# Gate and up projections of a feed-forward by Strassen's seven block products instead of eight

## The edit

Gate and up of a pair (one unit of 256 features, one block of 512 tokens) are computed as a product of 2 x 2 blocks of features by 2 x 2 blocks of hidden size and tokens, in Winograd's form of Strassen's scheme: seven products (each 12 matmuls of 256 columns, gate and up side by side in a bank) in place of eight. GpSimd forms three sums of weight blocks for gate and for up of a unit, and a difference that replaces one block in place, and four sums of blocks of the normed activations for a block of tokens; these are then taken apart into f16 hi and lo like the rest, seven operands where there were four. VectorE adds the products up, seven additions of 128x512 in a pair, of which each reads a bank, and ScalarE copies the first product out of its bank. The hidden values are then made from f32 tiles in SBUF. A group is now one unit (16 groups), so the down product collects over two chunks of 128 features and is then added to the residual; before, it collected over four.

```diff
-GU = 2
-THIRDS = 3 * GU
+THIRDS = 3
...
+    def sums(self, pool, g, r, c, first):
+        pool.wait_ge(self.s_w32, g * THIRDS + c + 1 + W320)
...
+        pool_.tensor_tensor(s1, a21, a22, ALU.add).then_inc(self.s_s1, 1)
+        pool.wait_ge(self.s_s1, g * 2 + c + 1)
+        pool_.tensor_tensor(s2, s1, a11, ALU.subtract).then_inc(self.s_s2, 1)
+        pool_.tensor_tensor(a21, a11, a21, ALU.subtract)
+        pool.wait_ge(self.s_s2, g * 2 + c + 1)
+        pool_.tensor_tensor(s4, a12, s2, ALU.subtract).then_inc(self.s_sums, 1)
...
-    GROUPS = UNITS // GU
+    GROUPS = UNITS
...
+    A11, A21_S3, A12, A22, S1, S2, S4 = range(7)
+    B11, B21, B22, T1, T3, T2, T4 = range(7)
...
+            nc.vector.scalar_tensor_tensor(out=plain(w_lo, r, c), in0=w32, scalar=GU_FACTOR, in1=plain(w_hi, r, c),
+                                           op0=ALU.mult, op1=ALU.subtract)
+            nc.vector.scalar_tensor_tensor(out=summed(w_lo, r, c), in0=sums32(c), scalar=GU_FACTOR, in1=summed(w_hi, r, c),
+                                           op0=ALU.mult, op1=ALU.subtract).then_inc(s_wlo, 1)
...
             @block.gpsimd
+                def x_sums(q):
+                    pool.wait_ge(norm.s_xn, BT * (q + 1))
+                    b12 = norm.xn[:, 2:4, 0:H]
+                    nc.gpsimd.tensor_tensor(x_operand(T1), b12, x_operand(B11), ALU.subtract).then_inc(s_t1, 1)
+                    nc.gpsimd.tensor_tensor(x_operand(T3), x_operand(B22), b12, ALU.subtract).then_inc(s_t3, 1)
...
+                    if not last:
+                        for c in GATE_UP:
+                            weights.sums(pool, g + 1, 1 - r, c, False)
...
             @block.tensor
+                def product(g, r, tb, first, bank, w, x, done):
...
+                    for c in GATE_UP:
...
+                        for e in range(2):
+                            for w_, x_ in ((w_hi, x_hi), (w_hi, x_lo), (w_lo, x_hi)):
+                                last = nc.tensor.matmul(bank[:, c, :], w_[:, r, c, e, w, :], x_[:, tb, x, e, :],
+                                                        start=(n == 0), stop=(n == 5))
...
+                def pair(g, r, tb, first):
...
+                        pe.wait_ge(s_c12, p)
+                    product(g, r, tb, first, pA, A11, B11, s_p1)
...
+                        pe.wait_ge(s_u3, p)
+                    product(g, r, tb, first, pC, S2, T2, s_p6)
...
+                        pe.wait_ge(s_c21, p)
...
+                    product(g, r, tb, first, pB, A12, B21, s_p2)
...
+                    before(0, (0, 1, 2, 3))
...
+                    pe.wait_ge(s_c11, p + 1)
+                    product(g, r, tb, first, pB, S1, T1, s_p5)
+                    pe.wait_ge(s_q1, p + 1)
+                    product(g, r, tb, first, pA, S4, B22, s_p3)
...
+                    before(1, (0, 1))
...
+                    pe.wait_ge(s_u2, p + 1)
+                    product(g, r, tb, first, pC, A21_S3, T3, s_p7)
...
+                    before(1, (2, 3))
...
+                    pe.wait_ge(s_v, p + 1)
+                    product(g, r, tb, first, pB, A22, T4, s_p4)
...
             @block.scalar
+                def pair(g, r, tb, first, last):
...
+                    act.wait_ge(s_p1, p + 1)
+                    nc.scalar.activation(q1[:], pA[:], ACT.Copy).then_inc(s_q1, 1)
...
+                    act.wait_ge(s_c12, p + 1)
+                    gelu(p, 0)
...
+                    hidden_high(p, tb, 0)
...
+                    if not first and not last and tb in DECODED_AT:
+                        decoded_hi(act, g + 1, 1 - r, DECODED_AT[tb], False)
+                    act.wait_ge(s_c21, p + 1)
+                    gelu(p, 1)
...
+                    hidden_high(p, tb, 1)
...
             @block.vector
+                def pair(g, r, tb, first, last, written):
...
+                    ahead = first and 0 < tb < TB - 1
...
+                    dve.wait_ge(s_q1, p + 1)
+                    dve.wait_ge(s_p6, p + 1)
+                    sum_of(u2[:], pC, q1[:], s_u2)
+                    if ahead:
+                        x_low(tb + 1, 0)
+                    if not start:
+                        hidden_low(p - 1, tb + 1, 1)
+                    dve.wait_ge(s_p2, p + 1)
+                    sum_of(c_block(0, 0), pB, q1[:], s_c11)
...
+                    if ahead:
+                        x_low(tb + 1, 1, 2)
...
+                    if steady:
+                        if tb == 0:
+                            bits(written, h, 0)
+                            values(written)
+                            weights.scaled(rh, 0)
...
+                    dve.wait_ge(s_p5, p + 1)
+                    dve.wait_ge(s_u2, p + 1)
+                    sum_of(v[:], pB, u2[:], s_v)
+                    dve.wait_ge(s_p3, p + 1)
+                    dve.wait_ge(s_v, p + 1)
+                    sum_of(c_block(0, 1), pA, v[:], s_c12)
...
+                    hidden(p, 0)
...
+                    dve.wait_ge(s_p7, p + 1)
+                    sum_of(c_block(1, 1), pC, v[:], s_c22)
+                    sum_of(u3[:], pC, u2[:], s_u3)
+                    hidden_low(p, tb, 0)
...
+                    add_previous(0, 1)
+                    dve.wait_ge(s_p4, p + 1)
+                    dve.wait_ge(s_u3, p + 1)
+                    sum_of(c_block(1, 0), pB, u3[:], s_c21)
+                    add_previous(2, 3)
+                    hidden(p, 1)
...
+                    if ahead:
+                        x_low(tb + 1, 6)
+                    if first and tb < 2:
+                        moments(tb + 2, written)
+                        norm.shifts(dve, tb + 2)
+                    if first and tb in (1, 2):
+                        bits(written, 1, tb - 1)
+                        values(written)
+                        weights.scaled(1, tb - 1)
...
```

More of the change, by code:

```diff
@@ L47 @@
 W_SCALE = 2.0 ** 8
+GU_SCALE = 2.0 ** 6
+F_SCALE = 2.0 ** 9
 HIDDEN_SCALE = 2.0 ** -2
@@ L862, in values, with scaled @@
         return self.nc.vector.tensor_tensor(self.mag[:], self.mag[:], self.sign[:], ALU.bitwise_or)
[L864 to L868, removed]
+    def scaled(self, r, c):
+        self.nc.vector.tensor_tensor(self.w32[:, self.slot(r, c)], self.mag[:].bitcast(F16),
+                                     self.scale[:, c].unsqueeze(1).to_broadcast([P, 2, D]),
                                      ALU.mult).then_inc(self.s_w32, 1)
+    def sums(self, pool, g, r, c, first):
+        pool.wait_ge(self.s_w32, g * THIRDS + c + 1 + W320)
+        if not first:
+            pool.wait_ge(self.s_wlo, (g - 1) * THIRDS + c + 1)
+        a11, a21, a12, a22 = (self.w32[:, self.slot(r, c), :, o * P:(o + 1) * P] for o in range(4))
+        s1, s2, s4 = (self.s32[:, c, :, o, :] for o in range(3))
+        pool_ = self.nc.gpsimd
+        pool_.tensor_tensor(s1, a21, a22, ALU.add).then_inc(self.s_s1, 1)
[4 more added lines that the diff above has]
+        pool_.tensor_tensor(s4, a12, s2, ALU.subtract).then_inc(self.s_sums, 1)
 class Norm:
@@ L1012, in _ @@
                                                 ALU.subtract).then_inc(s_kvlo, 1)
+                    for c in range(FIRST_THIRDS):
+                        weights.sums(pool, 0, 0, c, True)
                 @block.vector
@@ L1154, in feed_forward @@
         ident = tab[:, T_ID:T_ID + P]
[L1156 to L1163, removed]
@@ L1178, in decoded_lo @@
[L1178 to L1186, removed]
@@ L1196, in feed_forward @@
[L1196 to L1208, removed]
+        XSIZE, HSIZE = TB * XOPS * 2 * H, 2 * 2 * TW
@@ L1243, in _, with body @@
+                def body(g, r, first, last):
+                    if first:
+                        x_sums(0)
+                        x_sums(1)
+                        for q in range(2, TB):
+                            norm.reciprocals(pool, q)
+                            x_sums(q)
+                    if not last:
+                        for c in GATE_UP:
+                            weights.sums(pool, g + 1, 1 - r, c, False)
+                over_groups(pool, body)
             @block.tensor
@@ L1244, in _, with transposes @@
             def _(pe):
[L1245 to L1251, removed]
+                def transposes(tb, k):
+                    made = {T1: s_t1, T2: s_t2, T3: s_t3, T4: s_t4}.get(k)
+                    if made is None:
+                        pe.wait_ge(norm.s_xn, BT * (tb + 1))
+                    else:
+                        pe.wait_ge(made, tb + 1)
+                    if tb == 0:
+                        past(pe, s_xlo, k - BT)
+                    elif tb == 1:
+                        pe.wait_ge(s_xlo, XOPS + max(k - BT, 0))
+                    else:
+                        pe.wait_ge(s_xlo, XOPS * tb + k)
+                    for i in range(2):
@@ L1256, in transposes @@
                     last.then_inc(s_tr, 1)
[L1258 to L1261, removed]
+                def product(g, r, tb, first, bank, w, x, done):
                     if first:
```

(213 more changed lines are left out.)

306 lines of the change are left out of this document (167 added, 139 removed).

## The program it belongs to

```python
# x: 2048 tokens (8 x 256) of 512; the layer is attention, a long-convolution mixing, and this:
def ffn(x, gate_W_packed, gate_scales, up_W_packed, up_scales, down_W_packed, down_scales):
    Wg = dequant_nvfp4(gate_W_packed, gate_scales)     # 4096 x 512, 4-bit codes, a scale per 32 values
    Wu = dequant_nvfp4(up_W_packed, up_scales)         # 4096 x 512
    Wd = dequant_nvfp4(down_W_packed, down_scales)     # 512 x 4096
    gate = jnp.einsum('th,nh->tn', xt, Wg)             # xt: 2048 x 512, layer-normed
    up = jnp.einsum('th,nh->tn', xt, Wu)
    gelu = jnp.tanh(0.7978845608028654 * (gate + 0.044715 * gate ** 3)) * gate * 0.5 + gate * 0.5
    inter = gelu * up
    return jnp.einsum('tn,hn->th', inter, Wd)

x = x + attn(layernorm(x)); x = x + mixing(layernorm(x), ctx); x = x + ffn(layernorm(x))
```

## The kernel as it stood

| | before |
|---|---|
| time, median of 3 (lowest to highest) | 1634.01 us (1631.03 to 1639.26) |
| the profiled execution, its span | 1631.57 us, 1629.8 us |
| TensorE matmul busy, granted clock over the span | 1502.8 us (92%), 0.97 |
| VectorE, ScalarE, GpSimd busy | 980.3, 498.4, 329.6 us |
| share of the chain that ended last: gate, up, down matmuls | 20%, 20%, 20% |
| 660 to 800 us (first group): TensorE, VectorE busy | 136.08, 69.98 of 140 us |
| 800 to 1000 us: TensorE, VectorE, ScalarE busy, granted clock | 200.00, 96.87, 41.92 of 200 us, 1.00 |
| GELU of a 128x512 bank, mean | 597 ns |
| decode of a third, besides the rows below: 4 tensor_scalar, 1 or | 419 ns each, 681 ns |
| GpSimd subtraction 128x512 (in the attention), mean | 1197 ns |

### Profiler output for the unedited kernel

The page is one execution under the profiler, slowest core; times in us unless marked ns, Lnnn a source line. Parts: engine busy times, 40 slices in busy tenths (PEclk is TensorE's granted clock), DMA queues, the critical chain, the costliest instruction groups (busy, mean ns, idle before and its releaser), DMA issues.

```text
span 1629.8 us, 21957 instructions
## 1 busy us (share of the span) xinstructions
PE 1502.8 (92%) x8624; PEld 747.4 (46%) x8624; DVE 980.3 (60%) x1401; ACT 498.4 (31%) x769; POOL 329.6 (20%) x209
## 2 busy tenths in 40 slices
PE   4778888759999958999999999999999999999998
PEld 2555656524444434444444444444444444444443
DVE  5879888749999996653562562462463463363222
ACT  3756667722222223321221121221221121121111
POOL 3546656736666600000000000000000000000000
PEclk9889999979999979999999999999999999999999
DMA  7566743222111102011020020020020010000001
GB/s 250 156 169 185 202 121 114 63 66 71 39 39 40 32 0 78 1 39 39 6 73 0 1 78 2 0 72 7 1 66 13 1 56 22 0 1 0 27 26 52
DMA packets 60218, 90.05 MB, mean 55 GB/s; under 512 B 4916, under 2 KB 38196, under 8 KB 59608
## 3 DMA queue, kind: packets, MB, share of 16 engines
q1 hardware_dynamic: 52720, 69.76, 14.3%
q10 hardware_dynamic: 7400, 18.89, 4.3%
HBM read 61.31 MB, written 27.26 MB: 54 GB/s over the span
## 4 chain that ended last, share of the span: by engine, by line
PE 60%; DVE 2%; ACT 0%; issue 0%; DVEq 0%; ACTq 0%
PE ff_p_gate L1276 20%; PE ff_p_up L1276 20%; PE ff_p_down L1292 20%; DVE ff_w_lo L1180 0%; DVE ctx_transposed L1376 0%; PE ff_p_xT L1253 0%; DVE weights L867 0%; DVE ff_hidden L1394 0%; ACT ff_hidden_hi L1346 0%; DVE ff_hidden_lo L1399 0%; DVE magnitude_bits L855 0%; ACT norm_t L1176 0%; DVE magnitude_bits L862 0%; DVE sign_bits L856 0%; DVE residual L1370 0%
## 5 line engine op out<-in xcount | busy, mean ns | idle before, releaser
L1394 DVE SCALAR_TENSOR_TENSOR ff_hidden<-ff_p_up,ff_gelu 128x512 f32<-128x512 f32 x128 | 88.5, 691 | 457.3 <-PE ff_p_up L1276 457.3
L1276 PE MATMUL ff_p_gate<-ctx_transposed,norm_t 128*128 128x512 f16 x1024 | 307.6, 382 | 6.6 <-DVE ff_w_lo L1180 3.9
L1276 PE MATMUL ff_p_up<-ctx_transposed,norm_t 128*128 128x512 f16 x1024 | 304.6, 379 | 0.0
L1341 ACT ACTIVATE ff_gelu<-ff_p_gate 128x512 f32<-128x512 f32 x128 | 76.4, 597 | 446.6 <-PE ff_p_gate L1276 446.6
L992 PE MATMUL p_conv<-pairs_hi,toeplitz_halves 128*128 128x512 f16 x640 | 194.8, 382 | 11.7 <-POOL pairs_lo L1011 11.4
L1276 PE MATMUL ff_p_gate<-ctx_transposed,ff_w_lo 128*128 128x512 f16 x512 | 195.6, 382 | 0.0
L1276 PE MATMUL ff_p_up<-ctx_transposed,ff_w_lo 128*128 128x512 f16 x512 | 194.0, 379 | 0.0
L1292 PE MATMUL ff_p_down<-norm_t,ff_hidden_hi 128*128 128x512 f16 x512 | 194.0, 379 | 0.0
L1292 PE MATMUL ff_p_down<-ff_w_lo,ff_hidden_hi 128*128 128x512 f16 x512 | 194.0, 379 | 0.0
L1292 PE MATMUL ff_p_down<-norm_t,ff_hidden_lo 128*128 128x512 f16 x512 | 194.0, 379 | 0.0
L1346 ACT ACTIVATE ff_hidden_hi<-ff_hidden 128x512 f16<-128x512 f32 x128 | 80.6, 630 | 320.9 <-DVE ff_hidden L1394 320.9
(11 more groups left out here) (142 smaller groups left out, 2101.1 us busy)
## 6 DMA issues: line engine op xcount, KB each, us to landing
qk_rows<-qk SPq DMA_DIRECT2D x96, 128.0 KB, 2.0
qk_stacked<-qk_rows SPq DMA_DIRECT2D x64, 192.0 KB, 2.9
codes<-packed SPq DMA_DIRECT2D x16, 768.0 KB
code_scales<-scales SPq DMA_DIRECT2D x16, 768.0 KB
toeplitz_rows<-norm_t ACTq DMA_DIRECT2D x16, 640.0 KB, 5.1
toeplitz_halves<-toeplitz_rows SPq DMA_DIRECT2D x32, 256.0 KB, 3.0
ctx_natural<-ctx_natural_in ACTq DMA_DIRECT2D x8, 512.0 KB, 3.8
ctx_transposed<-ctx_t ACTq DMA_DIRECT2D x4, 1024.0 KB, 6.2
```

Source lines behind the costliest of these rows:

```text
L1276: last = nc.tensor.matmul(bank[:], w[:, r, hc // 2, third, e, cols], x_[:, q, e, tokens], start=(m == 0), stop=(m == 11))
L1341: nc.scalar.activation(gelu[:, s_], pG[s_][:], ACT.Gelu_apprx_tanh, scale=GU_OUT).then_inc(s_gelu, 1)
L1394: nc.vector.scalar_tensor_tensor(out=hidden[:, s_], in0=pU[:], scalar=GU_OUT * HIDDEN_SCALE, in1=gelu[:, s_], op0=ALU.mult, op1=ALU.mult). ...
```

## Expected

The prediction took VectorE, with its waits in program order, to bound the feed-forward in place of TensorE. Middle pairs 15, last unit -5 and first unit 25 sum to 35 us more: 1668 us, range 1615 to 1712.

## Measured

The kernel now needs 3.3% more time.

| | before | after |
|---|---|---|
| median (lowest to highest) | 1632.52 us (1626.1 to 1639.26), 4 runs | 1685.34 us (1682.67 to 1690.31), 4 runs |
| ratio, 95% interval | | 1.0327 (1.0277 to 1.0376): slower |
| span of the profiled execution | 1629.8 us | 1680.8 us |

The page of the kernel after, part 1 (busy us, share of the span, instructions) and two groups of part 5, shows where the load went: TensorE is busy for 40 us less than before, VectorE for 417 us more, and the chain that ended last (part 4) now runs through VectorE for 35% and TensorE for 14%; before it was 60% TensorE.

What follows compares the result with a forecast made beforehand.

Steps and rivals of the forecast that it cites:

- TensorE would gain 1.2 us a pair: Feed-forward pair on TensorE: 15.5 us becomes 14.3, 77 us less over 64 pairs, if TensorE stays the bound.
- VectorE becomes the bound, through its waits too: Feed-forward pairs: VectorE's operations plus its program-order waits for ScalarE exceed TensorE's 14.3 us; slower had chance 0.66.
- the wait for ScalarE's copy behind the high part of the hidden values: Between pairs: VectorE's first sum waits for the copy of the first product on ScalarE, 0.63 + 0.6 us.
- A middle pair of 15.8 us: Pairs after the first unit: 15.5 to 16.2 us, some 15.8 with overlap; 0.3 over before, 15 us in 56 pairs.
- VectorE's own work: Each pair: fifteen 128x512 operations, 10.3 us, plus decoding and low parts of weight sums, about 4.0 us: 14.3 us.
- The first unit: First four pairs: low parts, moments and decodes make VectorE some 90 us against 62 and perhaps 6 of pauses; 25 added.
- The last unit: Last unit of the feed-forward: it decodes nothing, so 5 us come off.

## Looking back

### Why the prediction was right, and where its terms were off

The main cause of the slowdown from 1632.5 to 1685.3 us: the eighth of gate and up that TensorE saves never reached the time, because each pair waits for VectorE's program, and because preparing seven operands per token block made the first unit a chain of waits. Of the 51.0 us between the traces the start, the first five pairs and the end account for 39, the 55 middle pairs for 16, and three pairs of the last unit give 4 back. Set against the 14.35 us that TensorE's own work takes, the middle pairs, at 15.83, lose 81 us in all; moving one copy on ScalarE ahead, with all work kept, took 58 us off the kernel.

- **TensorE would gain 1.2 us a pair: right.** 256-column matmuls start 0.11 us apart, and in the last unit, without decoding, a pair takes 14.35 us against 15.54 before. Only that unit gets it.
- **VectorE becomes the bound, through its waits too: right, and shown.** The prediction named the wait for ScalarE's copy behind the high part of the hidden values, 1.23 us; the trace has 1.18. With that copy alone moved ahead the kernel took 1627.1 us, 58 us less and level with the kernel before (ratio 0.9988, 0.9969 to 1.0008); the middle pairs fell from 15.83 to 14.74 us, with VectorE as busy as it was and TensorE now at 98%.
- **A middle pair of 15.8 us: right in size, wrong in its parts.** It measured 15.83, and that the sum came so close is luck, for two errors cancel. VectorE's own work was put too high, 14.3 us a pair before any overlap; it is busy for 13.6, slowed steps included, and with GpSimd's weight sums cut to one column the four pairs of a unit, away from the loop's jump back, average 15.05 us (15.59 with the sums whole). Two terms that the prediction lacked filled the gap. GpSimd's sums slow the 16-bit decode beside them (419 ns became 511 and 600 on average): cutting them took 31 us off. And TensorE stands still for 1.7 to 4.3 us at each of the six jumps back of the loop: writing the loop out brought the pair to 15.65, 9.5 us in the middle pairs together (10 us by the medians).
- **The first unit: the cause was wrong and the size too small.** The prediction counted VectorE's work there, some 90 us for four pairs, 25 us net. They took 106.5 us with VectorE busy for 76 of them; the net is about 39 us with the start, the fifth pair and the end. The 14 us between 25 and 39 are most of the distance from the forecast 1668 us to the measured 1685. What the trace shows in its place is a chain from engine to engine: moments on VectorE, reciprocal on GpSimd, norm on ScalarE, the copy behind it, transposes through one bank. Two changes to it were tried. Moving only the moments and the shifts to earlier places took 8.4 us off, with the same work. Leaving out the preparation of two of the four token blocks took 29 us off once the loop was written out, twice the 14 us of VectorE's work in it, though it took work from the other engines too. (With the loop kept it took only 11: TensorE then stopped twice at each jump back, its waits there grew from 14 to 22 us, and the matmuls behind them ran at half speed. Why it stopped a second time is open.) The share of each other link is argued from the trace, not shown, and so is the clock's: about 60 matmuls of the first four pairs start twice as far apart as at full clock, some 7 us of TensorE's time by an estimate from these starts.
- **The last unit: right.** 5 us were forecast, 4 measured.

The Trainium skill, "SBUF — State Buffer", section "SBUF: two separate sides", says that VectorE and GpSimd share a pair of ports, as an exclusive lock, which VectorE needs in its 2-port modes and, against a GpSimd operation that reads SBUF, for two SBUF inputs. The trace fits this: the 16-bit steps took 0.94 us beside GpSimd's sums and 0.42 alone, while a sum that reads a bank stayed at 0.69.

### What to carry to other kernels

Before trading matmuls for additions, add up the in-order program of the engine that gets the additions, with its waits for other engines, one repetition long, and set it against the matmul time left: here 15.8 against 14.35 us, with 15.54 before. Look for a small operation that stands behind a late one in another engine's order; moving one copy was worth more here than the whole regression. Cost the first repetition on its own, as a chain from engine to engine: here VectorE and TensorE were each busy for only 71% of it, so the work of neither one explained its length.

### What the runs showed of the hardware that was not expected

- GpSimd additions of 128x256 f32 beside VectorE's 16-bit operations more than doubled the tensor_scalar steps, from 0.42 to 0.94 us, a cost of 2.0 us on each pair that had both.
- At all six jumps back of a loop with eight pairs to an iteration TensorE stood still for 1.7 to 4.3 us, 16 us in all, of which the profile puts 14 on no other engine; the kernel before has two jumps back in the same stretch and no such wait at either. Written out, the waits were gone. What TensorE waits for there no view names; that it is the fetch of instructions is a guess.
- Longer or repeated stops there were followed by matmuls at half speed. In the kernel with two token blocks left unprepared TensorE stopped for 1.92 us, ran eight matmuls, stopped again for 1.73 us, and then ran 5.0 us at a granted clock of 0.50 (1.2 GHz), 0.21 us from start to start; behind single stops of 1.7 to 2.0 us the starts stayed 0.11 us apart.
